# Delta mixer: 4x4 blocks inverted in closed form, one product for state and attention, state turned by VectorE

**Profile.** One profiled execution on the slowest core, in us unless ns is written; L12 is line 12 of the kernel. 1 busy time (PEld: TensorE's weight loads), 2 busy tenths in 40 slices (PEclk: granted clock), 3 DMA queues, 4 the chain that ended last, 5 costly groups with the idle time before them and its releaser, 6 DMA issues. The chain is left out here.

```text
span 2691.7 us, 70969 instructions
## 1 busy us (share of the span) xinstructions
PE 2311.8 (86%) x30608; PEld 1553.6 (58%) x30608; DVE 1671.2 (62%) x4041; ACT 1056.9 (39%) x1948; POOL 989.3 (37%) x891
## 2 busy tenths in 40 slices
PE   1899999999999999999999599998466766778698
PEld 0566666666666666666666366665255556533365
DVE  2576667666766676677667355555555553278576
ACT  3334333433443344334333233333333332365465
POOL 2145444554445444545454401010312120177211
PEclk9999999999999999999999799999677776789799
DMA  4000000000000000100000000000000000200000
GB/s 146 2 2 2 2 2 2 1 2 2 2 2 2 1 2 2 48 2 2 2 2 2 1 1 1 1 1 1 1 4 4 4 4 4 89 0 0 1 17 17
DMA packets 13798, 25.41 MB, mean 9 GB/s; under 512 B 2224, under 2 KB 10800, under 8 KB 12720
## 3 DMA queue, kind: packets, MB, share of 16 engines
q1 hardware_dynamic: 13488, 20.87, 2.1%
HBM read 18.77 MB, written 2.10 MB: 8 GB/s over the span
## 5 line engine op out<-in xcount | busy, mean ns | idle before, releaser
L768 DVE TENSOR_TENSOR enc_sm<-enc_b_sc,enc_cm 128x2048 f32<-128x2048 f32 x192 | 440.0, 2292 | 269.3 <-PE enc_b_sc L448 268.9
L678 ACT ACTIVATE enc_hid<-enc_b_b,wts_cols 128x512 f32<-128x512 f32 x192 | 132.0, 687 | 292.6 <-PE enc_b_b L578 292.6
L463 PE MATMUL enc_b_o<-enc_sm,enc_vx 128*32 128x128 f32 x6144 | 225.2, 275 | 19.4 <-DVE enc_sm L768 19.4
L463 PEld LDWEIGHTS enc_b_o<-enc_sm,enc_vx 128*32 128x32 f32 x6144 | 159.5, 109 | 109.3 <-issue 107.7
L448 PE MATMUL enc_b_sc<-enc_qx,enc_kf 32*128 32x256 f32 x3072 | 220.0, 400 | 0.0
L589 PE MATMUL enc_b_a<-wts_mats,enc_hid 128*128 128x128 f32 x1536 | 213.1, 282 | 0.0
L589 PEld LDWEIGHTS enc_b_a<-wts_mats,enc_hid 128*128 128x128 f32 x1536 | 187.5, 192 | 41.0 <-issue 25.6
L578 PE MATMUL enc_b_b<-enc_h1T,wts_mats 128*128 128x512 f32 x384 | 205.7, 618 | 3.0 <-ACT enc_h1T L717 1.6
L448 PEld LDWEIGHTS enc_b_sc<-enc_qx,enc_kf 32*128 32x128 f32 x3072 | 138.7, 184 | 91.0 <-issue 86.6
L1208 DVE TENSOR_TENSOR moe_hid<-moe_b_v,moe_act 128x512 f32<-128x512 f32 x128 | 88.4, 691 | 147.2 <-ACT moe_act L1128 147.2
L373 POOL TENSOR_TENSOR enc_ksq<-enc_k 128x512 f32<-128x512 f32 x48 | 50.0, 1042 | 312.1 <-ACT enc_k L692 312.1
(11 more groups left out here) (340 smaller groups left out, 5186.7 us busy)
## 6 DMA issues: line engine op xcount, KB each, us to landing
wts_mats<-in_enc_mats SPq DMA_DIRECT2D x6, 768.0 KB, 11.2
fir_tz<-in_dlt_long SPq DMA_DIRECT2D x4, 1024.0 KB, 9.0
wts_rows<-in_enc_rows SPq DMA_DIRECT2D x6, 448.0 KB, 11.9
top_resid<-in_x SPq DMA_DIRECT2D x8, 256.0 KB, 4.9
wts_mats<-in_moe_up SPq DMA_DIRECT2D x1, 2048.0 KB, 7.9
out_y<-moe_row SPq DMA_DIRECT2D x8, 256.0 KB, 2.3
wts_mats<-in_moe_down SPq DMA_DIRECT2D x1, 1024.0 KB, 10.0
late_up<-in_moe_up SPq DMA_DIRECT2D x1, 576.0 KB, 10.6
```

The lines of the kernel that those rows point to most:

```text
L463: ins = pe.matmul(where[r], vx[:, b, t, 8 * f + 2 * r + par, :], sm[:, t % 2, r, 2 * f + par, :], start=(f == 0 and par == 0), stop=(par = ...
L678: act.activation(hid[:, f, :], b_b[:, :], ACT.Relu, bias=cols[:, layer(it), K_BF1 + f:K_BF1 + f + 1]).then_inc(hid_ready, 1)
L768: dve.tensor_tensor(sm[:, t % 2, :, :, :], b_sc[:, :, :].rearrange("p r (j i) -> p r j i", j=4), cm[:, :].unsqueeze(1).unsqueeze(1).to_bro ...
```

**Starting point.**

| quantity | value |
|---|---|
| median of 3 runs | 2692.67 us (2692.12 to 2693.56) |
| profiled execution, its own time | 2693.48 us |
| span of the profiled execution | 2691.7 us |
| TensorE, VectorE, ScalarE busy over the span | 2311.8, 1671.2, 1056.9 us |
| stretch 2000 to 2050 us (all four mixer stages at work): TensorE, VectorE, ScalarE busy | 36.41, 31.52, 18.95 us |
| granted TensorE clock in that stretch, share of full speed | 0.76 |
| first and last product of state with keys and queries, start | 1987.4 and 2305.0 us |
| norms on GpSimd (L1410), mean of one | 5864 ns |

**Task.**

```python
strict_lower = jnp.tril(jnp.ones((chunk, chunk), bool), -1)
M = jnp.where(strict_lower, jnp.einsum('bhncd,bhnmd->bhncm', kbc, kc), 0.0)
T = solve_triangular(eye + M, eye, lower=True, unit_diagonal=True)
u = T @ vc
w = T @ kbc
def step(S, xs):
    q_i, k_i, u_i, w_i = xs
    attn = jnp.where(incl_lower, q_i @ k_i.swapaxes(-1, -2), 0.0)
    u_adj = u_i - w_i @ S
    out_i = q_i @ S + attn @ u_adj
    S = S + k_i.swapaxes(-1, -2) @ u_adj
    return (S, out_i)
```

**Modification.** The 4x4 diagonal blocks are now inverted in closed form: one reduction on VectorE packs them, two products on TensorE spread neighbouring rows, and VectorE finishes with a few narrow operations, an expansion and a turn. The coupling and inverse products, and the copy between them, are gone. Normalised keys and attention lie side by side in one tile, and one product per step writes both the state (transposed) and the attention part of the output. The state's copy by ScalarE is replaced by two 32-wide turns on VectorE. The later inverse steps and the fillers are placed at other points of the four queues, and the masks are built in fewer steps.

```diff
-            def couple_rows(g, q):
...
-            def inverse_rows(g, q):
...
+            def spread_rows(g):
+                pe.wait_ge(near_ready, g + 1)
...
+                flat = near[:, :, :].rearrange("p c j -> p (c j)")
+                pe.matmul(b_x[:, 0:NQ * BL], next_row[:, :], flat, start=True, stop=True)
+                pe.matmul(b_x[:, NQ * BL:2 * NQ * BL], third_row[:, :], flat, start=True, stop=True).then_inc(spread_done, 1)
...
-            def update(g, n):
+            def update_and_attend(g, n):
                 pe.wait_ge(u_ready, 8 * g + n + 1)
...
                 for q in range(2):
+                    slots = b_o[q][:, :].rearrange("p (s n) -> p s n", n=CH)
                     for h in range(HD):
-                        ins = pe.matmul(b_c[quad(h), q * CH:(q + 1) * CH], kn[quad(h), g % 3, cols(q, n)],
-                                        U[quad(h), n, q, :], start=False, stop=(n == NSTEP - 2),
-                                        skip_group_check=True)
-                ins.then_inc(s_done, 1)
-
-            def attend(g, n):
...
-                        ins = pe.matmul(b_o[q][quad(h), 2 * CH * n + CH:2 * CH * (n + 1)], U[quad(h), n, q, :],
-                                        AT[quad(h), g % 3, q * NSTEP + n, :], start=False, stop=True,
-                                        skip_group_check=True)
...
+                        if n < NSTEP - 1:
+                            ins = pe.matmul(slots[quad(h), 0:2 * n + 2:2 * n + 1, :], U[quad(h), n, q, :],
+                                            ka[quad(h), g % 3, :, cols(q, n)], start=(n == 0), stop=True,
+                                            skip_group_check=True)
...
@@ ScalarE @@
-            def coupled(g):
-                act.wait_ge(z_done, g + 1)
-                act.activation(Z[:, :, :].rearrange("p c n -> p (c n)"), b_z[:, :], ACT.Copy).then_inc(z_ready, 1)
...
-            def state(g, n):
-                act.wait_ge(s_done, 7 * g + n)
-                act.activation(S[:, n, :, :].rearrange("p q n -> p (q n)"), b_c[:, 0:2 * CH], ACT.Copy
-                               ).then_inc(s_ready, 1)
@@ VectorE @@
-            def first_columns(g):
...
-            def rows(g):
...
+            def near_blocks(g):
+                dve.wait_ge(ct_ready[0], g + 1)
+                dve.tensor_reduce(near[:, :, :], CT[:, 0, :, :].rearrange("p c (b j) -> p c j b", j=BL), AX.X, ALU.add
+                                  ).then_inc(near_ready, 1)
+
+            def near_inverse(g):
+                dve.wait_ge(spread_done, g + 1)
...
+                dve.tensor_tensor(step4[:, :, 0:2], next_near[:, :, 2:4], near[:, :, 1:2].to_broadcast([P, NQ, 2]), ALU.mult
+                                  ).then_inc(inv4_step, 1)
...
+                dve.tensor_tensor(GX[:, 1, :, :].rearrange("p c (b j) -> p c b j", j=BL),
+                                  inv4[:, :, :].unsqueeze(2).to_broadcast([P, NQ, CH // BL, BL]),
+                                  same[:, 0::BL].unsqueeze(1).unsqueeze(3).to_broadcast([P, NQ, CH // BL, BL]), ALU.mult
+                                  ).then_inc(x1_ready, 1)
                 dve.wait_ge(x1_ready, g + 1)
...
+                dve.transpose(T[:, :, :].rearrange("p c n -> p (c n)"), GX[:, 1, :, :].rearrange("p c n -> p (c n)")
+                              ).then_inc(t_ready, 1)
...
+            def state(g, n):
+                dve.wait_ge(s_done, 7 * g + n)
+                for q in range(2):
+                    ins = dve.transpose(S[:, n, q, :], b_o[q][:, 0:CH])
+                ins.then_inc(s_ready, 1)
...
                 if in_c:
-                    rows(g_c)
+                    turn_far(g_c)
                 if in_b:
                     normalise(g_b)
                 if in_d:
+                    state(g_d, 1)
                     residual(g_d, 1)
```

More of the change, by code:

```diff
@@ L1272 @@
 CH = 32
-LEVELS = 5
+BL = 4
 NSTEP = SEQ // CH
@@ L1298, in delta_mixer @@
         ones = s.sb("ones", [P, P])
-        full = s.sb("full", [P, 2, P])
+        full = s.sb("full", [P, 3, P])
         upper = s.sb("upper", [P, 2, P])
-        tmp = s.sb("tmp", [P, 2, P])
-        compact = s.sb("compact", [P, LEVELS + 1, CH])
-        couple = s.sb("couple", [P, 3, CH])
+        tmp = s.sb("tmp", [P, 3, P])
+        couple = s.sb("couple", [P, 2, CH])
+        strict = s.sb("strict", [P, CH])
+        same = s.sb("same", [P, CH])
+        eye4 = s.sb("eye4", [P, BL])
+        next_row = s.sb("next_row", [P, P])
+        third_row = s.sb("third_row", [P, P])
         eye = s.sb("eye", [P, CH])
@@ L1324, in delta_mixer @@
         MT = s.sb("MT", [P, NQ, CH])
-        CT = s.sb("CT", [P, 3, NQ, CH])
+        CT = s.sb("CT", [P, 2, NQ, CH])
+        near = s.sb("near", [P, NQ, BL])
+        step4 = s.sb("step4", [P, NQ, 3])
+        inv4 = s.sb("inv4", [P, NQ, BL])
         GX = s.sb("GX", [P, 2, NQ, CH])
         Fb = s.sb("Fb", [P, NQ, CH])
[L1328 to L1331, removed]
+        X = s.sb("X", [P, 2, NQ, CH])
+        T = s.sb("T", [P, NQ, CH])
         RT = s.sb("RT", [P, 2, CH])
@@ L1384, in _ @@
                                     pattern=[[1, P]], channel_multiplier=-1))
[L1385 to L1389, removed]
+            for i, size in enumerate((1, BL, CH)):
+                count = P // size
+                d3 = full[:, i, :].rearrange("p (a r) -> p a r", a=count)
                 s3 = ones[:, :].rearrange("p (a r) -> p a r", a=count)
@@ L1394, in _, with coupling @@
                                    pattern=[[size, count], [0, size]], channel_multiplier=-1).then_inc(masks, 1)
[L1396 to L1403, removed]
+            step(pool.memset(next_row[:, :], 0.0))
+            step(pool.memset(third_row[:, :], 0.0))
+            even = next_row[:, :].rearrange("p (a r) -> p a r", r=2)[:, :, 0]
+            pool.affine_select(out=even, in_=even, compare_op=ALU.not_equal, fill=1.0, base=-1,
+                               pattern=[[-2, P // 2]], channel_multiplier=1).then_inc(shifts, 1)
+            pair = third_row[:, :].rearrange("p (a r) -> p a r", r=BL)[:, :, 0:2]
+            pool.affine_select(out=pair, in_=pair, compare_op=ALU.not_equal, fill=1.0, base=-2,
+                               pattern=[[-BL, P // BL], [0, 2]], channel_multiplier=1).then_inc(shifts, 1)
+            def coupling(g, far):
+                if far:
+                    if g:
+                        pool.wait_ge(p1_done, g)
+                else:
                     pool.wait_ge(mt_ready, 2 * g + 2)
-                pool.tensor_tensor(CT[:, l, :, :], MT[:, :, :], couple[:, l, :].unsqueeze(1).to_broadcast([P, NQ, CH]),
-                                   ALU.mult).then_inc(ct_ready[l], 1)
+                    if g:
+                        pool.wait_ge(near_ready, g)
+                pool.tensor_tensor(CT[:, far, :, :], MT[:, :, :], couple[:, far, :].unsqueeze(1).to_broadcast([P, NQ, CH]),
+                                   ALU.mult).then_inc(ct_ready[far], 1)
             def norms(g):
@@ L1478, in couple_rows @@
                     for h in range(HD):
[L1479 to L1482, removed]
-            def inverse_rows(g, q):
[L1485 to L1504, removed]
+                        ins = pe.matmul(b_z[quad(h), c * CH:(c + 1) * CH], CT[quad(h), 1, c, :], T[quad(h), c, :],
                                         start=True, stop=True)
@@ L1555, in solve @@
                     for h in range(HD):
-                        ins = pe.matmul(b_c[quad(h), solved_at(n) + q * CH:solved_at(n) + (q + 1) * CH], X[quad(h), g % 3, q * NSTEP + n, :],
-                                        R[quad(h), n % 2, q, :], start=(n in (0, NSTEP - 1) and q == 0), stop=True,
-                                        skip_group_check=True)
+                        ins = pe.matmul(b_c[quad(h), solved_at(n) + q * CH:solved_at(n) + (q + 1) * CH], X[quad(h), g % 2, q * NSTEP + n, :],
+                                        R[quad(h), n % 2, q, :], start=True, stop=True)
@@ L1572, in attend @@
-            def attend(g, n):
[L1573 to L1578, removed]
-                        ins = pe.matmul(b_o[q][quad(h), 2 * CH * n + CH:2 * CH * (n + 1)], U[quad(h), n, q, :],
-                                        AT[quad(h), g % 3, q * NSTEP + n, :], start=False, stop=True,
-                                        skip_group_check=True)
-                if n == NSTEP - 1:
-                    ins.then_inc(o_done, 1)
+                        if n < NSTEP - 1:
+                            ins = pe.matmul(slots[quad(h), 0:2 * n + 2:2 * n + 1, :], U[quad(h), n, q, :],
+                                            ka[quad(h), g % 3, :, cols(q, n)], start=(n == 0), stop=True,
+                                            skip_group_check=True)
+                        else:
+                            ins = pe.matmul(slots[quad(h), 2 * n + 1, :], U[quad(h), n, q, :], ka[quad(h), g % 3, 1, cols(q, n)],
```

(164 more changed lines are left out.)

107 lines of the change are left out of this document (50 added, 57 removed).

**Outcome.** Faster: a run takes 1.1% less time than it did.

The changed kernel takes 2662.22 us, median of 4 runs (2656.18 to 2665.46), against 2692.39 us for the kernel before in the same session: a ratio of 0.9887, with a 95% interval of 0.9868 to 0.9906. It is 30.2 us faster. The profiled execution took 2662.41 us, with a span of 2660.7 us.

A forecast was written before the change was run, and what follows sets the result against it. TensorE's in-order queue bounds the mixer before, VectorE after. About 9 us per group removed, 4 us remaining after what VectorE gives back, over eight groups 32 us: 2661 us predicted, range 2630 to 2688.

The forecast's parts named there:

- TensorE's in-order queue sets the pace before: Delta mixer, kernel before: TensorE's queue, not VectorE, was said to set the pace, at some 40 us a group.
- Removal is worth about 9 us per group: TensorE's queue in the mixer: removed products, a wait and fewer pauses together were to save about 9 us per group.
- 5.4 us for products: Coupling, inverse and attention products leaving TensorE's queue: 3.6 + 2.3 us per group, less some 0.5 us for wider updates.
- 3 us for a wait ahead of the coupling product: TensorE's stand before the coupling product's first matmul, read as waiting for VectorE's turned tile: about 3 us per group, to go.
- 1 us for pauses marked "issue": TensorE's pauses marked issue: fewer instructions were to mean fewer of them, another 1 us per group saved.
- VectorE gives back about 5 us per group: VectorE in the mixer: its added work and waiting were to leave only 4 us of the 9 us saved per group.
- 3 us of turns: VectorE's two state turns a step, about 0.2 us each, were to cost 3 us per group.
- 7 x 0.9 us of standing still: VectorE was to stand blocked about 0.9 us between state turn and residual, seven times, time it could fill before.
- 1 us for the norms: VectorE's wait for the norms was to grow by about 1 us, since less work precedes it.
- VectorE becomes the pace, near 36 us a group: Delta mixer after the change: VectorE was to set the pace, near 36 us a group.
- The sum of 4 us per group, eight times: State chain of eight groups: 4 us of the 9 us remain per group, 8 x 4 = 32 us saved.
- The slow case: VectorE's filler work delays each state turn, the recurrence stretches to 43 us a group, ending near 2712 us; slower 0.11.

**Why the prediction was right, and where a step of it missed.**

The main cause of the measured outcome: the change takes 364 small matrix products per group out of TensorE's queue, and that queue stood in the recurrence. Left out of the kernel before without moving anything else, the coupling, inverse and attention products of seven groups were worth 38.6 us (2660.48 against 2699.03 us). The changed kernel gains 30.2 us, since the state turns that it puts on VectorE give back 22 to 28 us, while other parts of the change, not tested alone, pay for some of that.

- **TensorE's in-order queue sets the pace before: right.** With 256 more small products per group the kernel before took 63.4 us more, and without the three products 38.6 us less. The reading that VectorE's longest wait (for the state's product, 42.5 us between 1980 and 2180 us) was a wait for TensorE's queue holds: with the three products left out and nothing moved it is 33.9 us.
- **Removal is worth about 9 us per group: the wait was read rightly, the other two terms were mis-sized.** The prediction counted 5.4 us for products, 3 us for a wait ahead of the coupling product, and 1 us for pauses marked "issue". The removed products did fill 6.0 us per group, but more came back than the 0.5 us allowed for. The wider update takes 1.1 us more, the two spreading products, put at nothing, take 0.8 us, and the last chunk's attention product, which stays, 0.4 us. That leaves 3.7 us; TensorE's busy time as a whole fell by 1.9 us, from 31.9 to 30.0 us per group. The wait was VectorE's turned tile, as read: the product starts 0.07 us after that turn ends, and with the products left out the profile names the wait so, at 2.4 us per group. The pauses, leaving out the wait just named, fell from 32.2 us to 4.1 us in 200 us, which is 7.3 us per group before and 0.9 us after, and not by 1 us. It is no gain of that size, because TensorE now stands 34.7 us in the same stretch waiting for the turned state: standing time changed its name more than it went away. In all TensorE stands still 13.4 us per group before and 12.0 us after.
- **VectorE gives back about 5 us per group: near the measured cost, but not by its terms.** The terms named for it, 3 us of turns, 7 x 0.9 us of standing still and 1 us for the norms, add up to 10 us if all are counted; 5 is what the forecast of 36 us a group needed. Copying the state by ScalarE instead took 22 to 28 us off, 2.7 to 3.6 us for each of eight groups, or up to 5.1 us for each of the five groups with the recurrence at work; a granted clock of 0.80 in place of 0.73 is part of that. In the last group, which walks alone, turns and copies differ by only 0.2 us over six steps (19.2 and 19.0 us): the turns cost by what they stand behind and hold up. The turns keep VectorE busy 2.1 us per group, and it stands 0.8 us before a residual. The wait for the norms grew as said, from 19.5 us to 27.4 us over eight groups, 1.0 us each. The closed form does not cost quite what it replaces: 1.02 us for the reduction, about 1.0 us for five narrow operations and 1.40 us for expansion and turn, 3.4 us against 2.8 us. Missed was a collision with GpSimd that adds about 2 us per group to VectorE's work (last section).
- **VectorE becomes the pace, near 36 us a group: wrong as put.** This is the step that failed. With the recurrence at work a group takes 42.0 us, of which VectorE is busy 30.7 us. If VectorE alone set the pace, more work for TensorE would hide; but 256 more small products per group in the changed kernel still cost 43 to 47 us, two thirds or more of the 63.4 us that they cost before. Less work on VectorE also shows, 22 to 28 us. The recurrence passes through both queues at every step, and the other work in either queue lengthens it: neither engine is the pace alone.
- **The sum of 4 us per group, eight times: near in number, partly by luck.** The prediction took the state chain's 318 us as eight groups of 40 us. They are seven intervals of 42.8 us and the last group's walk of 17.4 us, and with the recurrence at work a group took 45.3 us. It went to 42.0 us, a gain of 3.3 us. The chain became 24.1 us shorter (317.6 to 293.5 us), not 32 us. The other 6 us came before the chain starts, where the prediction put nothing. The filling, from the norms of the first group to those of the third, behind which the recurrence starts, became 13.0 us shorter. The stretches on both sides of it lost 3.6 and 1.6 us, and the mixer itself started 2.0 us later. The loss ahead of the first norms fits a wait in the diff that the prediction left out: TensorE now waits for GpSimd's shift matrices and begins 8.9 us later, 6.9 us of them within the mixer. The slow case, 43 us a group where it had counted 40, would by that count end near 2717 us and not at 2712 us.

Open: the three products scaled from seven to eight groups come to some 44 us (an estimate, 38.6 x 8 / 7), and the turns give back 22 to 28, which leaves 16 to 22 of the 30.2 us. The other 8 to 14 us must come from what else was moved. About 6 us of them lie ahead of the recurrence: from the mixer's start to the norms of the third group the changed kernel gained 9.4 us, and the kernel with the three products left out only 3.0 us. In that filling TensorE stood 10.5 us ahead of the coupling product of two groups, a wait for VectorE's turned tile that the profile names there (1910.4 to 1981.5 us before the change):

```profile
PE dlt_z L1479 <- DVE dlt_T L1974: 10.5, 2, 7.1
```

With the products left out it is still 10.4 us, and in the changed kernel it is gone. It is large enough, as are the 2.4 us per group later on, but neither was tested alone, nor was the new order of the queues.

How the chain passes through both engines is seen in the changed kernel's timeline at the start of a group:

```profile
2017.77 0.65 PE L1563 MATMUL dlt_o<-dlt_ka,dlt_U 32*32 32x64 f32 x16
2017.81 0.70 DVE L1956 STREAM_TRANSPOSE dlt_GX<-dlt_Fb 128x512 f32<-128x512 f32 x1
...
2021.63 0.69 DVE L1895 TENSOR_TENSOR dlt_qn<-dlt_qk_tq,dlt_rn 128x512 f32<-128x512 f32 x1 [3.12 <-POOL dlt_rn L1420]
2022.24 0.68 DVE L1895 TENSOR_TENSOR dlt_ka<-dlt_qk_tq,dlt_rn 128x512 f32<-128x512 f32 x1
2022.84 0.31 DVE L1984 STREAM_TRANSPOSE dlt_S<-dlt_o 128x32 f32<-128x32 f32 x2
...
2023.21 0.65 PE L1539 MATMUL dlt_o<-dlt_kbq,dlt_S 32*32 32x64 f32 x16 [3.46 <-DVE dlt_S L1984]
2023.53 1.79 PEld L1518 LDWEIGHTS dlt_z<-dlt_GX,dlt_Fb 32*32 32x32 f32 x64
2023.63 1.93 PE L1518 MATMUL dlt_z<-dlt_GX,dlt_Fb 32*32 32x64 f32 x64
```

The new state is written by 2018.42 us. Its turn stands in VectorE's queue behind the normalisation, which waits 3.12 us for GpSimd, so it starts at 2022.84 us, and TensorE stands 3.46 us. Then TensorE's own queue puts 1.93 us of other products ahead of the next solve. A state copied by ScalarE does not stand behind the normalisation.

**What to carry to other kernels.**

In a recurrence that hops between engines with in-order queues, price a removed instruction where it stands in the queue, and price an added one by what it must stand behind, not by its own duration: two turns of 0.31 us together, in place of a copy of 0.22 us, cost the kernel 22 to 28 us over 56 steps, where the difference in duration alone makes 5 us. Do not declare one engine the pace from busy shares; add work to one engine, and take work from the other, and see which of the two moves the time. When work is moved to another place in a queue, look at what the other engines do at that moment: here one VectorE multiplication went from 650 to 1747 ns because it came to stand beside GpSimd's work.

**What the runs showed of the hardware that was not expected.**

First, a collision of VectorE with GpSimd. The multiplication of values by beta, 128x512, took 650 ns before (650 to 685 in all eight). After, in five of the eight groups, it took about 1747 ns. The row of the changed kernel, 1980 to 2180 us (busy us, mean ns):

```profile
L1915 DVE SCALAR_TENSOR_TENSOR dlt_vbT<-dlt_bT,dlt_vpad 128x512 f32<-128x512 f32 x5 | 8.7, 1747 | 0.0
```

Its timeline shows what ran beside it:

```profile
2030.19 3.17 DVE L1870 SCALAR_TENSOR_TENSOR dlt_conv<-dlt_pad,top_taps,dlt_conv 128x512 f32<-128x512 f32 x3
...
2031.33 3.15 POOL L1415 TENSOR_TENSOR dlt_CT<-dlt_MT,dlt_couple 128x512 f32<-128x512 f32 x2 [9.73 <-ACT dlt_MT L1753]
...
2033.29 1.75 DVE L1915 SCALAR_TENSOR_TENSOR dlt_vbT<-dlt_bT,dlt_vpad 128x512 f32<-128x512 f32 x1
2034.96 0.30 DVE L1984 STREAM_TRANSPOSE dlt_S<-dlt_o 128x32 f32<-128x32 f32 x2
...
2035.31 0.64 PE L1539 MATMUL dlt_o<-dlt_kbq,dlt_S 32*32 32x64 f32 x16 [1.91 <-DVE dlt_S L1984]
```

The three convolution steps take 3.17 us here and 2.32 us where GpSimd runs nothing of this kind; GpSimd's own two products have a mean of 1.60 us in the stretch, against 1.26 us before. The new order puts them at the same time. With the key and far products doubled, the order of events shifts, GpSimd starts 0.42 us after the multiplication has ended, and the row is back at 684 ns:

```profile
L1915 DVE SCALAR_TENSOR_TENSOR dlt_vbT<-dlt_bT,dlt_vpad 128x512 f32<-128x512 f32 x4 | 2.7, 684 | 0.0
```

The Trainium skill, "SBUF — State Buffer", section "Who interferes with whom", states that a VectorE instruction with two SBUF inputs contends with a GpSimd instruction that reads SBUF. The trace agrees: 1747 ns against 650 to 684 ns, all inputs in SBUF. The multiplication grows by about 1.1 us and the convolutions by 0.9 us per group (42 at 845 ns against 737 before, over five groups). What the collision costs the kernel as a whole was not tried by itself. It is there too when ScalarE copies the state (1751 to 1759 ns in five groups), so the 22 to 28 us gained there are not its absence.

Second, the pauses marked "issue". In 200 us of the mixer, the larger of the two instruction queues, whose bytes fall with TensorE's instructions (4.00 to 3.60 MB over the span), moved 49 transfers of 16 KB before and 39 after, by the DMA view. TensorE's pauses, leaving out the misnamed wait, fell from 32.2 to 4.1 us, far more than the transfers did, and with 256 more products per group in the changed kernel (43 transfers) they were 22.1 us again. The number of products does not explain them alone: with the same products as the changed kernel and the state copied by ScalarE (44 transfers) they were 14.3 us. That they are waits for these transfers was not tested.
